# Closing the last chunk of three edge stages in two parts, 48 and 16 columns

### What does this kernel compute?

```python
def _hypergraph_conv(x, node_idx, edge_idx, D_inv, B_inv, W, b):   # the first layer runs it twice
    xt = x @ W
    e = B_inv[:, None] * segment_sum(xt[node_idx], edge_idx)
    out = D_inv[:, None] * segment_sum(e[edge_idx], node_idx)
    return out + b
...
# the third layer: Wh = h @ W + b, Wr = Wh[row], Wc = Wh[col]
sim = dot / maximum(nr * nc, EPS)                 # dot = sum(Wr * Wc), nr and nc are norms
prop_pos = segment_sum((base * relu(sim))[:, None] * Wc, row)
prop_neg = segment_sum((base * -relu(-sim))[:, None] * Wc, row)
```

### What does the change do?

The last of the 26 chunks leaves the loops. Its gathers signal two semaphores, one for columns 0 to 47 and one for 48 to 63, and everything that follows in the stage is done for the one part and then for the other. FB, UB and MB get space for one more column per feature, so that the parts lie behind one another. In the similarity stage the program order on ACT and DVE is written out anew for the last chunk.

```diff
-    def gathers(pool, table, idx, rows, idx_in, rows_in, free, go, w, n):
+    def gathers(pool, table, idx, rows, idx_in, rows_in, free, go, w, n, tail=(), tail_in=()):
...
+        def closing(i, b):
+            free(pool, i, b)
+            pool.wait_ge(idx_in[b], (i + 1) * 16)
+            pool.sem_inc(go, 1)
+            for k, (c0, c1) in enumerate(tail):
+                for j in range(c0, c1):
+                    pool.indirect_dma_start(rows[b][:, j, :], None, table,
+                                            bass.IndirectOffsetOnAxis(ap=idx[b][:, j:j + 1], axis=0)).then_inc(tail_in[k], 16)
+        if tail:
+            all_but_last(pool, gather, n)
+            closing(n // 2 - 1, 1)
...
# sum_flat
+        LC, LI, TAIL = NCH - 1, NCH // 2 - 1, ((0, 48), (48, T))
...
# sync
-                store(NCH // 2 - 1, 1)
-                sp.wait_ge(stored, NCH * 16)
+                dist.store(sp, LI, 1, 0)
+                for n, (c0, c1) in enumerate(TAIL):
+                    sp.wait_ge(out_made, LC + n + 1)
+                    part = to[0:EP, :].rearrange("(p t) f -> p t f", p=P)[:, LC * T + c0:LC * T + c1, :]
+                    sp.dma_start(part, OUT[:, c0:c1, :]).then_inc(stored, 16)
...
# scalar
+                def closing():
+                    dist.act(act, LI, 1, 0)
+                    for n, (c0, c1) in enumerate(TAIL):
+                        w = c1 - c0
+                        act.wait_ge(begun, 3 + n)
+                        k = keep[o][:, LC * T + c0:LC * T + c1].unsqueeze(1).to_broadcast([P, FM, w])
+                        act.activation(tail_mask(n)[:, :, 1:w + 1], k, ACT.Copy).then_inc(masked, 1)
+                        act.wait_ge(tail_in[n], 16 * w)
...
+                        act.activation(tail_of(n)[:, :, 1:w + 1], rows[1][:, c0:c1, :].rearrange("p t f -> p f t"),
+                                       ACT.Copy).then_inc(taken, 1)
+                        if not mean:
...
+                            act.activation(OUT[:, c0:c1, :], tail_of(n)[:, :, 1:w + 1].rearrange("p f t -> p t f"),
+                                           ACT.Copy).then_inc(out_made, 1)
...
# vector: distance halves, then for each part memset of a mask column, carried column, scans, last column, multiplication
...
# similarity_pass, scalar
-                step(NCH // 2 - 1, 0)
-                step(NCH // 2 - 1, 1, last=True)
+                step(LI, 0, last=True)
+                act.wait_ge(own_in, NCH * 16)
+                act.wait_ge(own_kept, LC * NR + 2)
+                for n, (c0, c1) in enumerate(TAIL):
+                    act.activation(tail_view(UB_all, n, W_)[:, :, 1:wide[n]], own[:, c0:c1, :].rearrange("p t f -> p f t"),
+                                   ACT.Copy).then_inc(taken, 1)
+                dist.act_first(act, LI, 1, 0)
+                for n, (c0, c1) in enumerate(TAIL):
+                    act.wait_ge(begun, 3 + n)
+                    k = keep["s"][:, LC * T + c0:LC * T + c1].unsqueeze(1).to_broadcast([P, fit[n], c1 - c0])
+                    act.activation(tail_psum(mask_flat, n)[:, :, 1:wide[n]], k, ACT.Copy).then_inc(masked, 1)
+                    act.wait_ge(scanned, LC + n + 1)
+                    act.activation(tmp[:, c0:c1, :], by_edge(tail_view(MB_all, n, F)[:, :, 1:wide[n]]), ACT.Copy).then_inc(out_made, 1)
+                    if n == 0:
+                        dist.act_second(act, LI, 1, 0)
...
# vector
+                def closing(n, c0, c1):
...
+                    dve.wait_ge(taken, LC + n + 1)
+                    dve.wait_ge(masked, LC + n + 1)
+                    dve.wait_ge(copied, n + 1)
+                    dve.wait_ge(closing_in[n], 16 * (c1 - c0))
...
-                pairs(dve, step)
...
+                all_but_last(dve, step)
...
+                dve.tensor_copy(kept[:, :], UB[:, :, 0]).then_inc(own_kept, 1)
+                dve.tensor_copy(last[:, :], MB[:, :, 0]).then_inc(carried, 1)
+                dve.memset(tail_psum(mask_flat, 0)[:, :, 0:1], 0.0).then_inc(begun, 1)
+                dist.dve(dve, LI, 1, 0, 0)
+                for n, (c0, c1) in enumerate(TAIL):
+                    closing(n, c0, c1)
+                    if n == 0:
+                        dve.memset(tail_psum(mask_flat, 1)[:, :, 0:1], 0.0).then_inc(begun, 1)
+                        dist.dve(dve, LI, 1, 0, 1)
```

More of the change, by code:

```diff
@@ L937, in gather, with all_but_last @@
                                         bass.IndirectOffsetOnAxis(ap=idx[b][:, j:j + 1], axis=0)).then_inc(rows_in[b], 16)
-        pairs(pool, gather, n)
+        def closing(i, b):
[9 more added lines that the diff above has]
+            closing(n // 2 - 1, 1)
+        else:
+            pairs(pool, gather, n)
+    def all_but_last(eng, step, n=NCH):
+        step(0, 0)
+        step(0, 1)
+        with eng.Fori(1, n // 2 - 1) as i:
+            step(i, 0)
+            step(i, 1)
+        step(n // 2 - 1, 0)
     def pairs(eng, step, n=NCH):
@@ L1332, in sum_flat @@
         idx_in, rows_in = S("idx"), S("rows")
+        tail_in = [q(f"closing_rows{n}") for n in range(len(TAIL))]
         go, begun, masked, taken, scanned, carried, shared, out_made, stored = (q(n) for n in (
@@ L1337, in sum_flat @@
             rows = [alloc(c, f"rows{b}", [P, T, F]) for b in range(2)]
-            FB, OUT = alloc(c, "FB", [P, F, TB]), alloc(c, "OUT", [P, T, F])
+            FB_all, OUT = alloc(c, "FB", [P, F * (TB + 1)]), alloc(c, "OUT", [P, T, F])
+            FB = FB_all[:, 0:F * TB].rearrange("p (f t) -> p f t", t=TB)
             mask, pa, gains = ps(c, "mask", [P, FM, TB]), ps(c, "pa", [P, P]), ps(c, "gains", [P, 4, F])
@@ L1343, in sum_flat @@
             sums_by_edge = FB[:, :, 1:TB].rearrange("p f t -> p t f")
+            tails, tail_masks, at = [], [], 0
+            for c0, c1 in TAIL:
+                w = c1 - c0 + 1
+                tails.append(FB_all[:, at:at + F * w])
+                tail_masks.append(mask_flat[:, 0:FM * w])
+                at += F * w
+            tail_of = lambda n: tails[n].rearrange("p (f t) -> p f t", f=F)
+            tail_mask = lambda n: tail_masks[n].rearrange("p (f t) -> p f t", f=FM)
             dist = Distances(c, name, first, 1, pa, gains, ss)
@@ L1360, in _ @@
                 pairs(sp, step)
-                store(NCH // 2 - 1, 1)
-                sp.wait_ge(stored, NCH * 16)
+                dist.store(sp, LI, 1, 0)
[3 more added lines that the diff above has]
+                    sp.dma_start(part, OUT[:, c0:c1, :]).then_inc(stored, 16)
+                sp.wait_ge(stored, (LC + len(TAIL)) * 16)
                 sp.wait_ge(dist.stored, NCH * 16)
@@ L1366, in _ @@
             def _(pool):
-                gathers(pool, table, idx, rows, idx_in, rows_in, lambda e, i, b: e.wait_ge(taken, i * 2 + b - 1), go, T, NCH)
+                gathers(pool, table, idx, rows, idx_in, rows_in, lambda e, i, b: e.wait_ge(taken, i * 2 + b - 1), go, T, NCH, TAIL, tail_in)
             @block.tensor
@@ L1397, in step @@
                         act.activation(OUT[:, :, :], sums_by_edge, ACT.Copy).then_inc(out_made, 1)
-                pairs(act, step)
+                def closing():
[7 more added lines that the diff above has]
+                        if n == 0:
+                            act.wait_ge(carried, LC + 2)
+                            act.wait_ge(out_made, LC)
+                        act.activation(tail_of(n)[:, :, 1:w + 1], rows[1][:, c0:c1, :].rearrange("p t f -> p f t"),
+                                       ACT.Copy).then_inc(taken, 1)
+                        if not mean:
+                            act.wait_ge(stored, LC * 16)
+                            act.wait_ge(scanned, LC + n + 1)
+                            act.activation(OUT[:, c0:c1, :], tail_of(n)[:, :, 1:w + 1].rearrange("p f t -> p t f"),
+                                           ACT.Copy).then_inc(out_made, 1)
+                all_but_last(act, step)
+                closing()
             @block.vector
@@ L1428, in step, with closing @@
                         dve.tensor_tensor(OUT[:, :, :], sums_by_edge, w, ALU.mult).then_inc(out_made, 1)
-                pairs(dve, step)
-                dve.wait_ge(carried, NCH + 1)
-                dve.wait_ge(begun, 2)
-                dve.tensor_copy(last[:, 0:F], FB[:, :, T]).then_inc(carried, 1)
+                def closing():
+                    dist.dve(dve, LI, 1, 0, 0)
+                    dist.dve(dve, LI, 1, 0, 1)
+                    if mean:
+                        dve.tensor_copy(share_p, share[:, LC * T:LC * T + T]).then_inc(shared, 1)
+                    dve.wait_ge(begun, 2)
+                    dve.wait_ge(carried, LC + 1)
+                    dve.tensor_copy(last[:, 0:F], FB[:, :, 0]).then_inc(carried, 1)
+                    for n, (c0, c1) in enumerate(TAIL):
+                        w = c1 - c0
+                        dve.memset(tail_mask(n)[:, :, 0:1], 0.0).then_inc(begun, 1)
+                        dve.wait_ge(carried, LC + 2 * n + 2)
```

(114 more changed lines are left out.)

### What does the profiler show before the change?

How to read it: one execution, slowest core, us unless ns; L and a number is a source line. 1 busy time by engine, 2 the same in 40 slices (tenths; PEclk the granted TensorE clock), 3 DMA queues, 4 the chain that set the end, 5 groups by cost and what they waited for, 6 DMA issues and landing times. The chain is left out here.

```text
span 16330.6 us, 93537 instructions
## 1 busy us (share of the span) xinstructions
PE 3614.9 (22%) x21094; PEld 2683.5 (16%) x21094; DVE 9555.9 (59%) x12329; ACT 5448.4 (33%) x5839; POOL 11692.9 (72%) x12292
## 2 busy tenths in 40 slices
PE   2333356666311111111111111111211111100000
PEld 1222245555210000000000111111100000100000
DVE  7777776666562333322222377777466666578787
ACT  1111134444202222223333244444033333244442
POOL 6777757777527777767777677776677776777776
PEclk7555577777655555555555555555555555555555
DMA  2222222222352222212222244433233332344443
GB/s 86 59 62 63 59 88 82 82 82 82 119 220 54 59 59 64 59 51 59 59 64 59 61 131 130 134 127 124 58 86 86 86 89 80 112 155 160 157 157 111
DMA packets 573846, 1516.37 MB, mean 93 GB/s; under 512 B 266952, under 2 KB 267485, under 8 KB 530066
## 3 DMA queue, kind: packets, MB, share of 16 engines
q1 hardware_dynamic: 179342, 1028.88, 17.1%
q0 software_dynamic: 392160, 467.91, 13.0%
q10 hardware_dynamic: 2068, 16.12, 0.2%
HBM read 714.46 MB, written 803.57 MB: 93 GB/s over the span
## 5 line engine op out<-in xcount | busy, mean ns | idle before, releaser
L936 POOL DMA_INDIRECT rows<-tab,idx x4992 | 4714.8, 944 | 1584.4 <-issue 1520.4
L578 POOL DMA_INDIRECT moved_rows<-recs,sidx x1664 | 1611.6, 969 | 542.9 <-issue 504.7
L1821 POOL DMA_INDIRECT rows<-tab,idx x1664 | 1583.9, 952 | 534.8 <-issue 506.8
L936 POOL DMA_INDIRECT rows<-in_x,idx x1664 | 1588.4, 955 | 512.3 <-issue 506.8
L936 POOL DMA_INDIRECT rows<-sums,idx x1664 | 1570.2, 944 | 511.7 <-issue 506.8
L1419 DVE TENSOR_TENSOR_SCAN FB<-mask,FB 128x1430 f32<-128x1430 f32 x156 | 463.8, 3028 | 1839.1 <-ACT FB L1392 1839.1
L999 PE MATMUL dist_ps<-dist_w,a3T 65*128 65x512 f32 x416 | 392.8, 1099 | 4302.6 <-ACT a3T L1027 4290.0
L999 PEld LDWEIGHTS dist_ps<-dist_w,a3T 65*128 65x128 f32 x416 | 122.0, 324 | 4443.3 <-issue 4225.8
L1392 ACT ACTIVATE FB<-rows 128x4096 f32<-128x4096 f32 x52 | 371.2, 7138 | 1351.2 <-DMA rows<-tab,idx 756.9
L1066 DVE TENSOR_REDUCE small<-SQ 128x16 f32<-128x1024 f32 x104 | 127.4, 1225 | 1081.4 <-ACT SQ L1046 724.9
L1832 PE MATMUL lg<-bd_fcr,attrT 128*128 128x128 f32 x1664 | 338.9, 394 | 1729.8 <-DVE lx L1902 1718.3
(11 more groups left out here) (478 smaller groups left out, 19049.4 us busy)
## 6 DMA issues: line engine op xcount, KB each, us to landing
sums<-DN SPq DMA_DIRECT2D x128, 1664.0 KB, 6.7
rows<-tab,idx POOLq DMA_INDIRECT x6656
spread<-zeros SPq DMA_DIRECT2D x52, 1040.0 KB
own<-spread SPq DMA_DIRECT2D x26, 2080.0 KB
sums<-rows SPq DMA_DIRECT2D x26, 2048.0 KB, 6.6
dists<-Y SPq DMA_DIRECT2D x104, 512.0 KB, 2.7
recs<-sums SPq DMA_DIRECT2D x26, 2048.0 KB, 12.1
sums<-OUT SPq DMA_DIRECT2D x26, 2048.0 KB, 6.9
```

Of the source, the lines that this page charges most:

```text
L578: pool.indirect_dma_start(moved_rows if fill else rec, bass.IndirectOffsetOnAxis(ap=idx[b][:, j:j + 1], axis=0), recs[b][:, j, :], None).t ...
L936: pool.indirect_dma_start(rows[b][:, j, :], None, table, bass.IndirectOffsetOnAxis(ap=idx[b][:, j:j + 1], axis=0)).then_inc(rows_in[b], 16)
L1821: pool.indirect_dma_start(rows[b][:, j, :], None, table, bass.IndirectOffsetOnAxis(ap=idx[b][:, j:j + 1], axis=0)).then_inc(rows_in[b], 16)
```

### How long did it take before?

| what | value |
|---|---|
| median of 3 runs | 16326.86 us (16326.52 to 16355.13) |
| the profiled execution, its own time | 16332.36 us |
| its span in the trace | 16330.6 us |
| busy POOL, DVE, ACT, PE | 72%, 59%, 33%, 22% of the span |
| gathers in the three stages (L936) | 0.94 us each, 0.30 us idle between two |
| last gather issued: conv1d, conv1s, similarity | 6976.32, 9097.94, 13817.71 us |
| conv1d, three scans after it (L1419) | 8.92 us together, from 6985.97 |
| conv1s: FB copy, scans, OUT copy, next stage begins | 9100.48 (7.14 us), 9107.72 (8.92), 9116.73 (7.50), 9131.50 |
| similarity, last chunk: first distance half on DVE; first scan (L2423) | from 13800.96; at 13820.36 |
| ACT's flags (L2370) and a3T copy (L1027) before the last chunk | 13779.84 (0.76 us), 13794.62 (0.25 us) |

### Did it help?

Run time stayed within half a per cent, down by 0.14%.

The kernel took 16309.14 us (median of 22 runs, 16304.9 to 16336.17), against 16344.03 us for the kernel before in the same comparison (22 runs, 16325.72 to 16358.64). The ratio is 0.9986 with a 95% interval from 0.998 to 0.9992: a gain of about 0.14%, small but clear of zero. The times of both kernels fall in two groups some 26 us apart, and the median of the kernel before lies in the gap between them, so a difference is read within a group and not from the two medians: 16328.9 to 16306.9 in the lower one, 16355.2 to 16333.1 in the upper one, 22 us in both (medians of each group, from the single times).

What follows compares the result with a forecast made beforehand. The prediction took gathers, one row per 1.25 us on GpSimd, to bound all three stages' bodies, leaving only tails to change. Two sum stages at -40 us together and the similarity stage at +13 gave -27: 16300 us, range 16286 to 16316.

Steps and rivals of the forecast that it cites:

- Only the tails are at stake.: All three stages: gathers bound the body, one row per 1.25 us on GpSimd; only the tail after the last rows can change.
- unrolled gathers that lose their pace: Sum stages: closing gathers, now straight code, slow down, so these stages save nothing and 13 us remain: 16340 us; no own chance.
- last rows that wait behind the store: Sum stages: last rows wait behind the store, so these stages save nothing and 13 us remain: 16340 us; no own chance.
- A sum stage saves 21 us, because after the last rows land 10.2 us remain instead of 31.1.: Each sum stage's tail: a quarter of 23.8 us, 0.5 us extra instructions and a 3.7 us store remain, saving 21 us.
- I take off 1 us each for the store of 48 columns beside the last gathers.: Both sum stages: the 48-column store now runs beside the last gathers, costing 1 us each; together they save 40 us.
- The similarity stage ends 13 us later, since its flags are written only behind the first distance half, and that half behind the copies into UB.: Similarity stage end: distance work ends 7 us later, flags follow, VectorE starts near 13829; end near 13890.5 instead of 13877.6.
- -27 us in sum, 16300 us.: Whole kernel: sum stages -40 us and similarity stage +13 us give -27 us, 16300 us, range 16286 to 16316.
- within 0.2%: Whole kernel's time against before: within 0.2% had chance 0.71, faster by over 0.2% 0.25, slower by over 0.2% 0.04.

### Why was the prediction right on the balance and wrong on one term?

The main cause of the outcome: closing the last chunk in two parts took 38 us off the tails of the two sum stages (33.5 to 16.1 us and 33.9 to 13.0 us, from the last gather's start to the next stage) and added 12 us to the similarity stage's tail (59.9 to 72.1 us). The balance in the two traces is -26 us. The single times of either kernel fall in two groups 26 us apart, and within either group the change gains 22 us; the ratio is 0.9986. The steps of the prediction, each in short:

- "Only the tails are at stake." This held: POOL was busy 11692.9 us before and 11693.1 after, and gathers still cost 0.94 us with 0.30 us between them, unrolled or in a loop. The prediction named two ways in which the sum stages might save nothing, unrolled gathers that lose their pace and last rows that wait behind the store; the first did not come about.
- "A sum stage saves 21 us, because after the last rows land 10.2 us remain instead of 31.1." This held: 10.3 us in the first sum stage (6977.52 to 6987.83) and 10.6 in the second (9078.76 to 9089.34).
- "I take off 1 us each for the store of 48 columns beside the last gathers." This is the step that failed: the size was given without a row behind it, and both sum stages were taken to behave alike. In the first sum stage the store cost 3.3 us, the wait for the last rows growing from 2.4 to 5.7 us; in the second it cost nothing in the profiled execution, and 3.3 us as well in two of three later traces with the same sum stages (tails of 16.3, 16.3 and 13.0 us). With the store held back until the last rows had landed, the first stage's tail was 12.7 us instead of 16.1, which shows the store as the cause. So the second of the two ways named above did come about, at 3.3 us and not at the whole gain.

  In the traces of the kernels that issue that store as soon as its columns are ready, the rows came after 5.7 to 5.9 us whenever the store was issued 0.4 to 0.5 us after the last gather began (six times), and after 2.4 us whenever it was issued 0.9 to 1.0 us after (twice). In all six the delayed rows are seen within 0.2 us of the moment that store lands; in the first sum stage it was issued at 6972.24 and took 5.4 us, and the copy that waits for the rows begins at 6977.52. The Trainium skill, "DMA: Bandwidth & Descriptors", section on queues, rings and completion order, says that a completion signal lands only after every earlier write of the same DMA engine, across its queues; the nearly equal times agree with that, though no run here looked into the DMA engines' order, and a rival, that the two transfers merely share the engines, was not tested. That the second sum stage escaped in the profiled execution is luck of half a microsecond.
- "The similarity stage ends 13 us later, since its flags are written only behind the first distance half, and that half behind the copies into UB." This held in mechanism and size: +12.2 us, the first scan 8.4 us later against the last gather (8.6 were forecast), 48 columns in 30.3 us (30.6). Writing the flags ahead of the distance half brought the tail to 58.4 us, below the 59.9 before the change, so the flags' place alone accounts for the loss. The copies put back under the scans as well brought it to 50.5 us. The stage did not lose because it was split. How it does with the copies early and the flags still late, no run shows.
- "-27 us in sum, 16300 us." Against the times the sum was 5 us too large. The store accounts for 1 to 5 us of that (3.3 or 6.6 us instead of 2 for both stages), depending on whether the second sum stage meets it as well; the stages outside the three differ by up to 5.6 us between traces of the same group, so the rest can't be assigned. That 16309.14 us lies in the range is in part luck. The three times given, 16326.52 to 16355.13 us, already held two groups, their median happened to lie in the lower one, and so did 12 of the 22 executions of the new kernel: with one fewer there its median would have been about 16318 us, above the range. The range made no room for the upper group, about 16333 us.
- The largest chance, 0.71, went to "within 0.2%", a class that holds both no change at all and the 0.17% that the prediction's own -27 us come to. The measured gain of 0.14% is inside it too, but the interval of the ratio (0.998 to 0.9992) does not reach 1: the gain is real.

### What carries over to other kernels?

When a stage's gathers are paced by one engine, only what follows the last rows counts, and closing the last chunk in a large and a small part took nearly all of the large part's work off that tail in the two sum stages. It did so only where every producer of the large part, flags and operand copies included, was issued in each engine's program ahead of unrelated work; in the similarity stage 0.7 us of flags behind an unrelated chain turned a gain of 1.5 us into a loss of 12 us. And a store that becomes ready just as the last gather is issued is worth holding until the rows have landed, if it has slack: that shortened one tail from 16.1 to 12.7 us, while its worth in the kernel's time was not measured.

### What did the runs show of the hardware that was not expected?

The two groups of times, 24 to 26 us apart in every kernel that was run more than once, are seen in one place of the traces: the 1664 gathers of the attention stage between the second convolution and the similarity stage. Groups of POOL's instructions by line over the whole span (count, busy us, mean ns, idle), first the kernel after the change, whose profiled execution is of the lower group, then the kernel with the flags first, whose profiled execution is of the upper one:

```profile
L1908 POOL DMA_INDIRECT rows<-tab,idx x1664 | 1584.3, 952 | 534.7 <-issue 506.8 <-ACT idx L1930 27.9
```

```profile
L1908 POOL DMA_INDIRECT rows<-tab,idx x1664 | 1611.1, 968 | 534.8 <-issue 506.8 <-ACT idx L1930 28.0
```

The same instructions at the same count take 26.8 us more, 952 against 968 ns each in the mean, while the idle time between them is the same. All six traces fit: four have 952 or 953 ns, and 967 and 968 ns stand in the kernel with the store held and in the one with the flags first. The gathers as a whole are not slower, as their median is 0.94 us in both. Some 60 of the 1664 are longer than 0.97 us, 61 in the one trace and 63 in the other, and what these take beyond 0.944 us each is 14.1 us in the one and 40.9 us in the other, which is the whole difference. All but one of these start while VectorE runs the two multiplications of line 2009 that the stage has once in each of its 64 chunks, 2.15 us together. One such pair of rows from each trace, lower group first:

```profile
9827.95 2.15 DVE L2009 TENSOR_TENSOR PV<-PV 128x864 f32<-128x864 f32 x2 [3.64 <-ACT PV L1940]
9828.78 1.05 POOL L1908 DMA_INDIRECT rows<-tab,idx  x1 [0.30 <-issue]
```

```profile
9840.64 2.15 DVE L2009 TENSOR_TENSOR PV<-PV 128x864 f32<-128x864 f32 x2 [3.64 <-ACT PV L1940]
9840.84 1.67 POOL L1908 DMA_INDIRECT rows<-tab,idx  x1 [0.30 <-issue]
```

These gathers end 0.27 and 0.28 us before the multiplications do, and all 63 of the upper trace end 0.27 to 0.29 us before them. The earlier one starts under them, the longer it takes: in the lower group it starts 0.78 us after them in the median and takes 1.12 us, in the upper one 0.27 us after them and takes 1.61 us. So the groups differ in how the gathers fall against VectorE's step. No run moved that step to test it, and why an execution settles in the one or the other no run shows.
